# Two graph layers on one core: the end of layer one rewoven with the first tiles of layer two, one flag in place of two, and the last layer's normalisation divided among three engines

## The chip, the cores and the metric

The kernel runs on one core of a Trainium2 chip. A core has five engines with queues of their own: TensorE (PE; its weight loads are listed as PEld), VectorE (DVE), ScalarE (ACT), GpSimd (POOL) and SyncE (SP), which here issues transfers. An engine executes its instructions in order, and engines wait for one another only at semaphores. The metric is the device time of one execution in microseconds (us), lower is better; the kernel before is given by the median of three runs.

## The reference

There are N = 6250 nodes with 128 features, and E = 206250 edges sorted by their target `dst`, each with 128 features. Cut to what is computed:

```python
# layer one
e_sum = segment_sum(edge_attr, dst); cnt = segment_sum(1, dst)
e_agg = e_sum / max(cnt, 1)
h = relu(concat([x, e_agg, u]) @ W1 + b1)            # 384 -> 256
x = layernorm(x + h @ W2 + b2)                       # 256 -> 128
# layer two
agg = segment_sum(x[src], dst)
h = relu(bn(((1 + eps) * x + agg) @ W1 + b1))        # 128 -> 128
h = bn(h @ W2 + b2) + x
out = layernorm(x + h)
```

## The kernel before, in words

Nodes are held as 49 tiles of 128 (`TILES`), in 7 blocks of 7 tiles (`BT`, `NBLK`). Four stages follow each other.

**Edge stage.** 101 units of 2048 edges (`UNITS`) stream in through a ring of four buffers; SP loads a unit when its buffer's matmuls are done. For each unit DVE makes a one-hot matrix (`hot`, line 866), ACT widens it (`expand`, 638), PE multiplies it with the edge rows (`products`, 1227 and 1230), ACT copies the sums (`copy_unit`, 645), PE turns and places them (`turned`, 1242 and 1243), and DVE adds them into `acc` (`add`, 879). Line 1014's `side_work` hangs other DVE work behind some units: there the sortedness of `dst` and the windows are checked (lines 1046 to 1071), and the first flag, `missed`, goes DVE, PE (line 1359, after unit 11), DVE.

**Blocks of layer one.** When the units of a block are in, its chain runs, a step every so many units later, written by hand: `behind(u, k)` names the block whose units ended k units ago, and each engine has a `layer0(u)` with its steps. The order is: `turn_counts` (PE 1250), `count_degrees` (DVE 887), `sum_tiles` and `spread_degrees` (PE 1258, 1270), `edge_means` (DVE 901), `find_starts` and `read_starts` (PE 1262, DVE 907), `load_sources` (seven indirect gathers by POOL, 572), `turn_rows` (PE 1277) and `copy_turned` (ACT 657), four pieces of `hidden` (PE 1289 for the x part, 1291 for the edge part) and `relu` (ACT 666), `outs` (PE 1298), `split_sources` and `mask_half` (DVE 913 to 928), `spread_slots` (PE 1309) and `copy_slots` (ACT 673), `add_residual`, `row_stats`, `row_moments` (DVE 938, 945, 953), `root` (ACT 680), `row_scales` (DVE 960), `normalize` (ACT 685), `high_part` (ACT 691) and `low_part` (DVE 967). Blocks 0 to 5 run beside later units. Behind the last unit every engine reads the flag `missed` and steps over the code for it. Then block 6 runs its whole chain alone (PE lines 1390 to 1403, ACT 755 to 763, DVE 1118 to 1137); in its middle a second flag, `general`, is made and read.

**Tiles of layer two.** The gather of neighbours is a product with counts. For each tile DVE compares sources with numbers (`tile_lo`, line 297, 8192 wide; `tile_hi`, line 305), PE builds counts (`tile_build`, 322), ACT evacuates them in eight groups (`tile_evacuate`, 333), PE multiplies the counts with all nodes (`tile_sum`, 351, woven into the next tile's build), and ACT, DVE and POOL put the sums together (360, 366, 369, 374, 377). `over_tiles` unrolls the first and last tiles and loops over the rest. Before the loop DVE does, in this order: `tile_lo(0)`, a wait for block 6's `hidden`, `tile_hi(0)`, block 6's steps, a wait for its slots. PE's first build waits for the same slots.

**Last layer.** For each block: `second_turn` (PE 1408, ACT 768), `second_hidden` (PE 1415), `second_relu` (ACT 777), `second_out` (PE 1424), then on DVE the sum with the residual (1180), statistics (1185, 1189), after ACT's root (814) a reciprocal (1192) and seven normalisations (1195), and SP stores the block. POOL makes the residual rows x + b (`residual`, 556). ACT's order is `second_relu(b+1)`, `second_turn(b+2)`, root(b); DVE finishes block b before it begins b+1.

Of the kernel before, what the change touches and what calls it, by code (L numbers as in the profile page):

```python
# [33 lines left out]
N = 6250  # L34
# [18 lines left out]
BT = 7  # L53
# [14 lines left out]
SMALLS = 15  # L68
SLOTW = 2 * PAIRS
# [5 lines left out]
def build(nc, x, src, dst, attr, glob, w1a, b1a, w2a, b2a, gin_eps, w1b, b1b, g1, be1, m1, v1,  # L75
# [4 lines left out]
    with ctx:  # L80
# [10 lines left out]
        mlp = ring[:, RING * 1024:RING * 1024 + 4 * BLK].rearrange("p (a c) -> p a c", a=4)  # L91
# [3 lines left out]
        dst_f = index[:, 2, :].rearrange("p (g j) -> p g j", j=EPP)  # L95
        rel16 = index[:, 3, :].bitcast(BF16)[:, 0:NG * EPP]
# [3 lines left out]
        hi_hot = both[:, 0:PT].bitcast(BF16).rearrange("p (b g h q) -> p b g h q", b=2, g=PAIRS // Q, h=TILES)  # L100
# [54 lines left out]
        misses = sb("misses", [P, 4])  # L155
        early = sb("early", [1, NBLK - 1])
        bad = sb("bad", [P, 2])
        flags_i = sb("flags_i", [1, 2], I32)
# [27 lines left out]
        start_ps = hid_ps[0][:, 0:BT]  # L186
        total_ps = hid_ps[1][:, 0:P]
        bias_ps = psC[3][:, NG:NG + 3]
        miss_ps = psC[3][:, NG + 4:NG + 5]
        bad_ps = psC[0][:, 0:1]  # L190
# [4 lines left out]
        def row(name):  # L195
# [3 lines left out]
        dst_in, x_in, weights_in, small_in, padded, stored, x_again = (  # L199
            sem(n) for n in ("dst_in", "x_in", "weights_in", "small_in", "padded", "stored", "x_again"))  # L200
# [10 lines left out]
        misses_made, miss_mm, missed_ready, bad_made, bad_mm, general_ready = (  # L211
            sem(n) for n in ("misses_made", "miss_mm", "missed_ready", "bad_made", "bad_mm", "general_ready"))
        hot16_ready, onehot_ready, seg_mm, seg_copied, seg_turned, group_added = (
            sem(n) for n in ("hot16_ready", "onehot_ready", "seg_mm", "seg_copied", "seg_turned", "group_added"))
        L0, REDO = ({n: sem(f"{pre}_{n}") for n in (
            "deg_mm", "deg_read", "rdeg_ready", "totals_mm", "totals_ready", "start_mm", "start_ready", "spread_mm",
            "eT_ready", "xT_mm", "xT_ready", "h_mm", "h_ready", "y_mm", "y_read", "resid_ready", "stats_ready",
            "mv_ready", "std_ready", "rstd_step", "rstd_ready", "normed", "hi_copied", "split_done",
            "sources_in0", "sources_in1", "mask_step", "masks_made", "slot_mm", "slot_ready")}
            for pre in ("first", "redo"))  # L220
        L1 = {n: sem(f"second_{n}") for n in (
            "xT_mm", "xT_ready", "h_mm", "h_ready", "y_mm", "y_read", "resid_ready", "stats_ready", "mv_ready",
            "std_ready", "rstd_ready", "normed")}
# [3 lines left out]
        general_z, src_in, x1_stored, idx_copied, idx_seen, redo_left, general_left, acc_staged = (  # L227
# [155 lines left out]

        def over_tiles(eng, body):

            twos = (TILES - 4) // 2
            for t in range(2):
                body(t, t)
            with eng.Fori(0, twos) as i:
# [1103 lines left out]
```

## Time and profile before

| | |
|---|---|
| runs | 798.06, 802.05, 809.88 us; median 802.05 |
| the profiled execution | 799.81 us, its span 797.3 us |
| busy share of the span | PE 88%, DVE 67%, ACT 62%, POOL 27% |
| moved by DMA | 117.27 MB, most of it edge rows, 1024 KB a unit |
| indirect gathers | 49, 5.6 us each from issue to landing |

The span is the time between the first and the last record of the profiled execution. Rows of the timeline merge like instructions that follow each other: start, length, engine, line, operation, tiles and count, and in brackets how long the engine had been idle and what ended that. Rows of windows give the busy time of engines between two times of the span, and the clock that was granted to TensorE as a share of full speed (1.00 is 2.4 GHz, 0.50 is 1.2 GHz). Times of a row are read as positions in the span. Matmul records overlap, so the step between two such rows tells more than one row's length.

### The profile page before, as it was taken

To read this page: it belongs to the slowest core of one execution; us is meant where nothing else is said; L and a number is where in the kernel's file an instruction comes from. 1 tells how busy PE (TensorE), PEld (TensorE's weight loads), DVE (VectorE), ACT (ScalarE), POOL (GpSimd) and SP (SyncE) were. 2 spreads that over 40 slices of the span, in tenths; PEclk is the share of its full clock that TensorE was granted. 3 is DMA by queue.
4 is the path that set the end of the run, shared out by engine and by line. 5 is a ranking of instruction groups with operands and counts; after the bars stand their busy time and mean duration, and the time that the engine had idled before them with its cause. 6 is when DMAs were issued, how large, how long until landed. Compare 5 with 4: busy or idle time off the path is not lost.

```text
span 797.3 us, 36441 instructions
## 1 busy us (share of the span) xinstructions
PE 698.9 (88%) x15918; PEld 587.9 (74%) x15918; DVE 533.5 (67%) x859; ACT 495.7 (62%) x813; POOL 212.5 (27%) x187
## 2 busy tenths in 40 slices
PE   1797998989898989673999999999999999999862
PEld 1576776777777676552998998989998989988652
DVE  5554344455445453446889888988988988984297
ACT  1422335354545445415888988988998998898341
POOL 6220200304040404050133233233233233322231
PEclk9957899999999999866999999999999999999996
DMA  9997999999999999100000000000000000000022
GB/s 287 335 347 285 371 332 384 356 370 365 369 368 360 365 357 379 68 11 2 5 1 0 0 0 0 0 0 0 0 0 0 0 0 0 0 1 3 2 78 84
DMA packets 65675, 117.27 MB, mean 147 GB/s; under 512 B 3891, under 2 KB 11149, under 8 KB 65585
## 3 DMA queue, kind: packets, MB, share of 16 engines
q1 hardware_dynamic: 64033, 114.63, 40.9%
q0 software_dynamic: 1568, 1.61, 0.7%
q8 instruction: 52, 0.85, 0.4%
q14 instruction: 22, 0.18, 0.1%
HBM read 113.03 MB, written 4.03 MB: 147 GB/s over the span
## 4 chain that ended last, share of the span: by engine, by line
PE 73%; DMA 10%; DVE 9%; issue 3%; ACT 2%; POOL 1%; DVEq 0%; SPq 0%; POOLq 0%
PE psC L351 34%; PE psB L322 11%; PE psB L1227 11%; DMA ring<-in_edge_attr 9%; PE psC L1242 3%; PE psC L1298 2%; PE psB L1289 2%; PE psB L1291 2%; PE psC L1243 2%; PE psB L1230 2%; DVE zn L1195 1%; DVE stats L1185 1%; DVE zn L840 1%; ACT xn L685 1%; POOL sources L572 1%
## 5 line engine op out<-in xcount | busy, mean ns | idle before, releaser
L333 ACT ACTIVATE acc<-psB 128x784 f16<-128x784 f32 x392 | 311.7, 825 | 38.9 <-PE psB L322 36.0
L351 PE MATMUL psC<-acc 64*128 64x256 f16 x4802 | 324.5, 271 | 0.0
L297 DVE TENSOR_TENSOR ring<-zn,lo_iota 128x8192 bf16<-128x8192 bf16 x49 | 218.7, 4464 | 38.0 <-PE psB L322 37.4
L351 PEld LDWEIGHTS psC<-acc 64*128 64x128 f16 x4802 | 218.6, 95 | 18.4 <-issue 0.2
L374 POOL TENSOR_TENSOR sources<-sources 128x128 f32<-128x128 f32 x49 | 90.5, 1846 | 267.9 <-DVE sources L369 267.9
L638 ACT ACTIVATE onehot<-hot 128x512 f32<-128x512 bf16 x101 | 68.0, 675 | 142.6 <-DVE hot L866 142.5
L322 PE MATMUL psB<-index,ring 64*128 64x49 bf16 x6272 | 145.5, 185 | 11.0 <-ACT acc L333 6.8
L322 PEld LDWEIGHTS psB<-index,ring 64*128 64x128 bf16 x6272 | 132.6, 94 | 29.0 <-ACT acc L333 13.1
L1227 PE MATMUL psB<-ring,onehot 128*32 128x128 f32 x3232 | 121.1, 294 | 21.9 <-DMA ring<-in_edge_attr 11.2
L879 DVE TENSOR_TENSOR acc<-acc,psC 128x140 f32 x101 | 30.4, 301 | 158.7 <-PE psC L1243 155.6
L1227 PEld LDWEIGHTS psB<-ring,onehot 128*32 128x32 f32 x3232 | 90.7, 117 | 44.9 <-issue 23.6
L572 POOL DMA_INDIRECT sources<-src_pad,start_i x49 | 52.9, 1080 | 251.2 <-DVE start_i L907 210.9
L305 DVE TENSOR_TENSOR index<-zn,hi_iota 128x3136 bf16<-128x3136 bf16 x49 | 87.3, 1782 | 5.7 <-PE psB L1291 5.7
L866 DVE TENSOR_TENSOR hot<-index,win 128x512 bf16<-128x512 bf16 x101 | 50.8, 503 | 0.8 <-issue 0.2
L1242 PE MATMUL psC<-place,seg 128*128 128x70 f32 x202 | 44.8, 306 | 1.1 <-ACT seg L645 1.1
L645 ACT ACTIVATE seg<-psB 128x129 f32<-128x129 f32 x101 | 27.4, 271 | 24.9 <-PE psB L1230 24.3
L1243 PE MATMUL psC<-place,seg 128*128 128x70 f32 x202 | 41.5, 289 | 0.0
L1230 PEld LDWEIGHTS psB<-ones,hot 128*128 128x128 bf16 x404 | 21.3, 119 | 23.5 <-issue 23.3
L556 POOL TENSOR_TENSOR yn<-xn,row_bc 128x896 f32<-128x896 f32 x14 | 29.1, 2087 | 30.1 <-DVE zn L1195 20.6
L1242 PEld LDWEIGHTS psC<-place,seg 128*128 128x128 f32 x202 | 33.0, 205 | 1.3 <-issue 1.1
L1243 PEld LDWEIGHTS psC<-place,seg 128*128 128x128 f32 x202 | 33.1, 206 | 0.0
L1230 PE MATMUL psB<-ones,hot 128*128 128x1 bf16 x404 | 29.5, 177 | 1.2 <-issue 1.2
(164 smaller groups left out, 611.5 us busy)
## 6 DMA issues: line engine op xcount, KB each, us to landing
ring<-in_edge_attr SPq DMA_DIRECT2D x100, 1024.0 KB, 9.1
out_rows<-zn SPq DMA_DIRECT2D x6, 448.0 KB
src_pad<-in_src SPq DMA_DIRECT2D x1, 805.5 KB
sources<-src_pad,start_i POOLq DMA_INDIRECT x49, 5.6
zn<-in_dst SPq DMA_DIRECT2D x1, 768.0 KB
ring<-in_edge_attr SPq DMA_DIRECT2D x1, 512.0 KB, 5.4
ring<-in_edge_attr SPq DMA_DIRECT2D x2, 256.0 KB, 6.6
w1a_s<-in_L_gnn_W SPq DMA_DIRECT2D x1, 384.0 KB, 4.7
```

Of the source, the lines that this page charges most:

```text
L297: nc.vector.tensor_tensor(out=lo_hot[:, tb, :, :, :], in0=tile_of(slot, t)[:, 0:PAIRS].rearrange("p (g q) -> p g q", q=Q).unsqueeze(2).to_ ...
L305: nc.vector.tensor_tensor(out=hi_hot[:, tb, :, :, :], in0=tile_of(slot, t)[:, PAIRS:SLOTW].rearrange("p (g q) -> p g q", q=Q).unsqueeze(2) ...
L322: last = nc.tensor.matmul(psB[g % 2][:, n, k * TILES:(k + 1) * TILES], lo_hot[half, tb, pair // Q, :, pair % Q], hi_hot[half, tb, pair // ...
L333: nc.scalar.activation(counts16[:, tb, :, 2 * GP * g:2 * GP * (g + 1)].rearrange("p h (k n) -> p h k n", n=2), psB[g % 2][:, :, 0:GP * TIL ...
L351: last = nc.tensor.matmul(psC[2 * tb + r][:, 0:2 * D], counts16[half, tb, h, :], x16[half, h, :, :].rearrange("p a f -> p (a f)"), start=( ...
L374: nc.gpsimd.tensor_tensor(out=sums[:, tb, 0:D], in0=sums[:, tb, D:2 * D], in1=sums[:, tb, 2 * D:3 * D], op=ALU.add).then_inc(pair_added, 1)
L572: nc.gpsimd.indirect_dma_start(sources[:, b % 2, t, :], None, src_pad, bass.IndirectOffsetOnAxis(start_i[:, c:c + 1].bitcast(U32), 0)).the ...
L638: nc.scalar.activation(onehot[:, u % 2, :, :, :], hot16[:, u % NHOT, :, :, :].rearrange("p h w j -> p h j w"), ACT.Copy).then_inc(onehot_r ...
L1227: nc.tensor.matmul(seg_ps[u % 2][h * WIN:(h + 1) * WIN, 0:D], onehot[:, u % 2, h, j, :], edges[:, u % RING, h, j, :], start=(j == 0), stop ...
L1230: last = nc.tensor.matmul(seg_ps[u % 2][:, D:D + 1], hot16[:, u % NHOT, :, :, j].rearrange("p h w -> p (h w)"), ones16[:, 0:1], start=(j = ...
L1242: nc.tensor.matmul(turn_ps[u % 2][:, 0:SPAN], seg[:, u % 2, 0:D], place[:, :], start=True, stop=True)
L1243: nc.tensor.matmul(turn_ps[u % 2][:, SPAN:2 * SPAN], seg[:, u % 2, D:D + 1].to_broadcast([P, P]), place[:, :], start=True, stop=True).then ...
```

## The change

- **One flag.** The flag `missed` and its branch behind the last unit are gone; `general` becomes `slow`, made once from all checks, and one general path stands at the program's end. PE's matmul for `missed` and its wait after unit 11 are gone. The checks hang behind units 5, 7, 9, 11, 13, 15 and 20, where they were at 5 to 10 and 12.
- **Blocks beside units.** Several steps of `layer0` move by a few units: `hidden` to k = 6 and 7, `outs` to 8 and 9, `add_residual` to 9, statistics to 10, masks to 11 and 12, `root` and `row_scales` to 12, `spread_slots`, `copy_slots`, `normalize` and `high_part` to 14, `low_part` to 15.
- **Block 6.** Its x rows are turned beside unit 99 (k = 11 of block 5), and `hidden` is cut in an x part and an edge part; the x parts run while degrees are read. Its gathers and residual have no flag before them. DVE does `tile_lo(0)` after the starts, `low_part(5)`, `tile_hi(0)`, the flag, then block 6's residual, statistics and scales, normalises 3 of 7 tiles itself (ACT 4), `tile_lo(1)`, `low_part(6)`; after the flag is read `tile_hi(1)`, `split_sources` and the masks, then `tile_lo(2)`. PE builds tile 0 before the slots of block 6, which come behind tile 1's build. ACT evacuates four groups of tile 0, normalises block 6, evacuates the other four.
- **Tiles.** POOL adds one operation to each tile, x + b into `xn`, behind `tile_z`'s second. The first three tiles are unrolled (two before); buffers of `lo_hot` and `hi_hot` change places.
- **Last layer.** POOL's residual of 7 tiles is gone; DVE's sum reads `xn`. ACT normalises 6 of 7 tiles, DVE one. `second_out(0)` goes ahead of the last `tile_sum`, and DVE's sum and statistics of block 0 go beside that. Products of layer two alternate between two pairs of banks.

The core of the diff:

```diff
+            for b in range(NBLK):
+                load_sources(L0, b)
+                if b + 2 < NBLK:
                     first_residual(L0, b + 2)
...
@@ tile_z (POOL)
+            nc.gpsimd.tensor_tensor(out=tile_of(xn, t), in0=tile_of(xn, t), in1=row_bc[:, 2, :], op=ALU.add
+                                    ).then_inc(L1["resid_ready"], 1)
...
@@ ACT, behind the units
             b = NBLK - 1
             copy_totals(L0, b)
-            copy_turned(L0, b)
             for i in range(4):
                 relu(L0, b, i)
-            copy_slots(L0, b)
+            tile_evacuate(act, 0, 0, range(4))
             root(L0, b)
-            normalize(L0, b)
+            normalize(L0, b, LATE)
             high_part(L0, b)
+            tile_evacuate(act, 0, 0, range(4, PAIRS // GP))
...
+            def second_norms():                      # ACT
+                for b in range(NBLK):
+                    if b + 1 < NBLK:
+                        second_relu(b + 1)
+                    if b + 2 < NBLK:
+                        second_turn(b + 2)
+                    root(L1, b)
+                    act.wait_ge(L1["rstd_ready"], b + 1)
+                    for t in range(BT - 1):
+                        last = nc.scalar.activation(zn[:, b * BT + t, :], yn[:, b % 2, t, :], ACT.Identity,
+                                                    bias=shifted[:, t:t + 1], scale=rstd[:, t:t + 1])
+                    last.then_inc(L1["normed"], 1)
...
@@ DVE, behind the units
             count_degrees(L0, b)
+            edge_means(L0, b)
+            read_starts(L0, b)
...
+            nc.vector.tensor_reduce(out=bad[:, :], in_=misses[:, :], axis=AX.X, op=ALU.add).then_inc(bad_made, 1)
...
+            tile_lo(dve, 0, 0)
+            for u in range(UNITS, READY[-1] + 16):
+                layer0(u)
+            dve.wait_ge(L0["slot_ready"], NBLK - 1)
+            tile_hi(dve, 0, 0)
             dve.wait_ge(bad_mm, 1)
+            nc.vector.tensor_copy(flags_i[0:1, 0:1], bad_ps[0:1, 0:1]).then_inc(slow_ready, 1)
+            add_residual(L0, b)
+            row_stats(L0, b)
+            row_moments(L0, b)
+            row_scales(L0, b)
...
+            for t in range(LATE, BT):
+                last = nc.vector.tensor_scalar(xn[:, b * BT + t, :], ...)
+            tile_lo(dve, 1, 1)
+            low_part(L0, b)
+
+            def second_add(b):
+                yb = yn[:, b % 2, :, :]
+                dve.wait_ge(L1["y_mm"], b + 1)
+                dve.wait_ge(L1["resid_ready"], BT * (b + 1))
+                if b >= 2:
+                    dve.wait_ge(L1["normed"], b - 1)
+                    dve.wait_ge(L1["late_normed"], b - 1)
...
+            def second_norms():                      # DVE
+                for b in range(NBLK):
+                    if b + 1 < NBLK:
+                        second_add(b + 1)
+                        second_stats(b + 1)
+                    second_scales(b)
+                    if b + 1 < NBLK:
+                        row_moments(L1, b + 1)
...
+                    if is_number(t, 0):              # DVE, body of the tiles
+                        split_sources(L0, NBLK - 1)
+                        for a in range(2):
+                            mask_half(L0, NBLK - 1, a)
...
@@ PE, behind the units
             pe.wait_ge(group_added, UNITS)
+            pe.wait_ge(L0["xT_ready"], b + 1)
             turn_counts(L0, b)
+            for i in (2, 3):
+                hidden_x(b, i)
             sum_tiles(L0, b)
             spread_degrees(L0, b)
+            pe.wait_ge(L0["slot_ready"], b)
+            for i in (0, 1):
+                hidden_x(b, i)
             find_starts(L0, b)
+            pe.wait_ge(L0["eT_ready"], b + 1)
+            for i in range(4):
+                hidden_e(L0, b, i)
...
             outs(L0, b, 0, BT)
-            spread_slots(L0, b)
-            pe.wait_ge(L0["slot_ready"], NBLK)
+            tile_build(pe, 0, 0)
...
             def second_out(b):
                 pe.wait_ge(L1["h_ready"], 2 * b + 2)
-                if b:
-                    pe.wait_ge(L1["y_read"], b)
+                if b >= 2:
+                    pe.wait_ge(L1["y_read"], b - 1)
...
+            def second_rest():
+                for b in range(1, NBLK):
+                    second_hidden(b)
+                    if b + 1 < NBLK:
+                        second_turn(b + 1)
+                    second_out(b)
```

## Rows read from the trace of the kernel before

**Rows 1.** Windows: window, length; busy us (count) of PE, PEld, DVE, ACT, POOL; clock

```profile
68.10:72.00 3.90, 3.90 (x50) 3.26 (x54) 0.40 (x2) 0.95 (x2) 0.00 (x0) 0.50 0.06 18
...
331.80:387.90 56.10, 30.65 (x441) 23.90 (x443) 32.89 (x61) 24.81 (x43) 11.23 (x7) 0.70 0.03 6
387.90:738.60 350.70, 349.22 (x10633) 314.67 (x10629) 304.98 (x187) 314.11 (x427) 110.90 (x94) 1.00 0.00 0
...
753.20:792.90 39.70, 22.81 (x133) 17.68 (x131) 36.32 (x168) 11.70 (x25) 10.44 (x5) 0.86 0.23 70
```

**Rows 2.** Timeline, PE in the edge stage: start, length, then the instruction

```profile
68.09 0.59 PE L1359 MATMUL psC<-bad,ones 128*128 128x1 f32 x2 [4.37 <-DVE bad L1067]
```

**Rows 3.** Timeline between the last unit and tile 2: DVE, PE, POOL

```profile
331.50 0.29 DVE L879 TENSOR_TENSOR acc<-acc,psC 128x140 f32 x1
...
341.67 0.23 DVE L887 COPY deg<-psC 128x4 f32<-128x4 f32 x2 [2.20 <-issue]
...
346.14 4.43 DVE L297 TENSOR_TENSOR ring<-zn,lo_iota 128x8192 bf16<-128x8192 bf16 x1 [0.58 <-DVE flags_i L1127]
356.24 1.79 DVE L305 TENSOR_TENSOR index<-zn,hi_iota 128x3136 bf16<-128x3136 bf16 x1 [5.67 <-PE psB L1291]
360.45 0.39 DVE L913 TENSOR_SCALAR hi_i<-sources 128x448 int32<-128x448 int32 x1 [2.42 <-DMA sources<-src_pad,start_i]
...
372.19 1.09 DVE L967 SCALAR_TENSOR_TENSOR acc<-xn,acc 128x896 f16<-128x896 f32 x1 [3.85 <-ACT acc L691]
...
387.92 0.69 PE L322 MATMUL psB<-index,ring 64*128 64x49 bf16 x32
...
347.05 4.34 POOL L572 DMA_INDIRECT sources<-src_pad,start_i  x1 [0.30 <-issue]
...
356.68 2.17 POOL L572 DMA_INDIRECT sources<-src_pad,start_i  x1 [0.30 <-issue]
```

**Rows 4.** Windows of DVE alone: split and masks; then residual to scales

```profile
360.40:364.30 3.90, 3.81 (x7) 1.00 0.00 0
364.30:368.40 4.10, 3.57 (x19) 0.61 0.02 4
```

**Rows 5.** Windows of PE alone: half a block's hidden; the last block's start

```profile
97.70:100.90 3.20, 3.20 (x11) 1.00 1.05 361
342.00:351.50 9.50, 8.26 (x27) 0.50 0.02 4
```

**Rows 6.** Timeline, prices: seven transposes; seven normalisations; eight groups of a tile

```profile
80.06 0.93 PE L1250 MATMUL psC<-ident,acc 128*128 128x128 f32 x7
...
334.57 2.80 ACT L685 ACTIVATE xn<-yn,shifted,rstd 128x128 f32<-128x128 f32 x7 [0.47 <-DVE shifted L962]
...
372.06 5.83 ACT L333 ACTIVATE acc<-psB 128x784 f16<-128x784 f32 x8
```

**Rows 7.** Timeline of the last layer: DVE's first block, ACT, PE

```profile
753.26 1.15 DVE L1180 SCALAR_TENSOR_TENSOR yn<-yn,psC 128x512 f32<-128x512 f32 x2 [5.74 <-PE psC L1424]
754.45 1.45 DVE L1185 BATCH_NORM_STATS2 stats<-yn 128x6 f32<-128x128 f32 x7
...
758.92 1.15 DVE L1180 SCALAR_TENSOR_TENSOR yn<-yn,psC 128x512 f32<-128x512 f32 x2
...
756.76 1.32 ACT L777 ACTIVATE ring<-psB,fold 128x448 f32<-128x448 f32 x2
...
761.37 1.73 PE L1424 MATMUL psC<-w2b_s,ring 128*128 128x128 f32 x14
...
782.80 3.32 PE L1424 MATMUL psC<-w2b_s,ring 128*128 128x128 f32 x14 [3.53 <-DVE yn L1180]
```

**Rows 8.** Timeline of the tile loop around one hand-over: DVE, POOL

```profile
646.78 4.43 DVE L297 TENSOR_TENSOR ring<-zn,lo_iota 128x8192 bf16<-128x8192 bf16 x1 [0.83 <-PE psB L322]
...
644.33 1.94 POOL L374 TENSOR_TENSOR sources<-sources 128x128 f32<-128x128 f32 x1 [4.82 <-DVE sources L369]
646.47 0.45 POOL L377 TENSOR_TENSOR zn<-zn,sources 128x128 f32 x1 [0.20 <-POOL sources L374]
```

More of the change, by code:

```diff
@@ L68 @@
 SMALLS = 15
+EARLY = 3
+LATE = 4
 SLOTW = 2 * PAIRS
@@ L327, in tile_build, with tile_evacuate @@
                     also(g)
-        def tile_evacuate(act, t, tb):
+        def tile_evacuate(act, t, tb, groups=range(PAIRS // GP)):
             act.wait_ge(summed, t + 1)
-            for g in range(PAIRS // GP):
+            for g in groups:
                 act.wait_ge(built, 8 * t + g + 1 + 2 * 8)
@@ L795, in _ @@
                 tile_sums_act(act, TILES - 1, 0)
-            with act.If(general != 0):
+                second_norms()
+            with act.If(slow != 0):
+                sweep_act(act, SW[0])
+                for b in range(NBLK):
+                    copy_turned(REDO, b)
+                    for i in range(4):
+                        relu(REDO, b, i)
+                    root(REDO, b)
+                    normalize(REDO, b)
                 sweep_act(act, SW[1])
@@ L1150, in body @@
+            with dve.If(slow == 0):
                 def body(t, tb):
-                    if is_tile(t + 1):
+                    if is_number(t, 2):
+                        dve.wait_ge(L0["slot_ready"], NBLK)
+                    if is_tile(t + 1) and not is_number(t, 0):
                         tile_lo(dve, t + 1, 1 - tb)
@@ L1447, in _ @@
                 second_turn(1)
+                second_out(0)
                 tile_sum(pe, TILES - 1, 0)
                 pe.wait_ge(z_ready, TWO + TILES)
-            with pe.If(general != 0):
+                second_rest()
+            with pe.If(slow != 0):
+                pe.wait_ge(L0["slot_ready"], NBLK - 1)
+                sweep_pe(pe, SW[0], 16)
+                pe.wait_ge(SW[0]["added"], NG * TILES)
+                for b in range(NBLK):
+                    turn_counts(REDO, b)
+                    spread_degrees(REDO, b)
+                    pe.wait_ge(REDO["eT_ready"], b + 1)
+                    if b == 0:
+                        pe.wait_ge(x_again, 32)
+                    turn_rows(REDO, b)
+                    for i in range(4):
+                        hidden(REDO, b, i)
+                    outs(REDO, b, 0, BT)
+                pe.wait_ge(REDO["normed"], NBLK)
                 sweep_pe(pe, SW[1], 16 * EPP)
@@ L1459, in _ @@
                 second_turn(1)
-            for b in range(NBLK):
-                if b + 1 < NBLK:
-                    second_hidden(b + 1)
-                if b + 2 < NBLK:
-                    second_turn(b + 2)
-                second_out(b)
+                second_out(0)
+                second_rest()
 _INS = ['x', 'src', 'dst', 'edge_attr_128', 'L0_gnn_u', 'L0_gnn_W1', 'L0_gnn_b1', 'L0_gnn_W2', 'L0_gnn_b2',
```

498 lines of the change are left out of this document (221 added, 277 removed).

## The prediction, made blind

> **What bounds the kernel now.** I read the chain of waits first, to cut the span at places where its kind changes, then windows over the pieces, then the timeline of each engine at the two seams. Four stages come out. Up to 331.8 us the edge rows stream in. That stage has a hole: from 68.1 to 72.0 the DMA share is 0.06 (the figure behind the clock), because PE stood 4.37 us for the matmul of the flag `missed` behind DVE's checks and the ring was not freed [rows 1, 2]. From 331.8 to 387.9 block 6 runs alone: 56.1 us in which PE has 30.7 us of work and DVE 32.9; nobody is full, so the order of the chain sets the time [rows 1]. From 387.9 to 738.6 PE is busy 349.2 of 350.7 us: tiles at about 7.4 us, bound by PE, which the change leaves alone [rows 1]. From 753.2 to 792.9 DVE is busy 36.3 of 39.7: the last layer is seven DVE periods of 758.92 - 753.26 = 5.66 us [rows 1, 7]. What the change is worth is decided in the second and the fourth stage.
>
> **Edge stage.** Without PE's wait the hole at 68.1 closes: DMA gets back at most the 3.9 us of that window. The checks still cost DVE their time, but with a unit or more between them. I take 3.5 (0 to 4). At its end, `hidden` and `outs` of block 5 come one or two units earlier; one half of `hidden` (3.2 us, [rows 5]) leaves PE's queue behind the last landings and one turn of seven (0.93, [rows 6]) enters it, so at most 2.3; I take 1.5 (0 to 3). The other moved steps lie beside a DMA stream that is full, and are costed at nothing; should the bunched ACT steps at k = 14 (2.80 for normalising, and about as much again for slots and high part) starve the ring, the 3.5 is where it would be seen. Together **-5** (0 to -7).
>
> **Block 6 and the first tiles.** I count from A, the end of the last addition (331.50 + 0.29, [rows 3]). Before, tile 2's build begins at 387.92, which is A + 56.1 [rows 3]; from there tiles run at PE's pace in both kernels. The new order, in us after A, at full clock, where DVE's queue is the spine:
> - second mask half 1.1 (four such operations are some 2.2 of the 3.9 of [rows 4]), then PE's slots of block 5 and seven transposes of counts (0.6, an estimate below the turns, and the turns' 0.9, [rows 6]): 2.8. The branch at which DVE spent 2.20 us there is gone [rows 3].
> - degrees, four small operations at some 0.2 like the first [rows 3], 0.7: 3.5. PE then has two x parts (half the matmuls of a 3.2 window: 1.6, [rows 5]), and totals and spread (seven turns and a little, less what overlaps degrees): 5.6. Edge means 1.15, the shape of DVE's 896-wide sums [rows 7]: 6.8.
> - PE's other two x parts begin before the means end; starts and the checks for the flag, small operations again, 1.6: 8.4. `tile_lo(0)` 4.4: 12.8. `low_part(5)` 1.1: 13.9. `tile_hi(0)` 1.8: 15.6 [rows 3].
> - meanwhile PE does four edge parts (3.2) and `outs` (twice the matmuls of the last layer's out, at most 3.5, [rows 7]) and is done at about 14.8, ahead of DVE: costed at nothing, its cover being the 8.4 to 15.6 of DVE's three operations.
> - residual, statistics, moments 3.3 of the 4.1 window [rows 4]: 18.9. ACT has by then done four groups of tile 0 (half of 5.83, [rows 6]): no wait. Root and scales, three short ones, 0.9: 19.9; three normalisations by DVE, at ACT's price of 0.4 each at most 1.2 [rows 6], taken as 0.9: 20.8.
> - `tile_lo(1)` 4.4: 25.2; `low_part(6)` 1.1 (ACT needs 1.6 for four normalisations and about 1.1 for the high part from 19.9 on, so it waits for nothing): 26.2; the flag's load and branch between nothing and the 2.20 of the old one [rows 3], nearer to nothing as no code is skipped, 0.6: 26.8; `tile_hi(1)` 1.8: 28.5; split and masks 3.9 [rows 4]: 32.4; `tile_lo(2)`, `tile_hi(2)` 6.2: **38.5**.
>
> Tile 1's build with tile 0's sum runs from 28.5 for about 8 us, then the slots: done near 37.5, just under this. So 56.1 - 38.5 = 17.6 us are won at best. Two things take from it. **Gathers.** POOL's seven issues begin at 7.9. One that met `tile_lo` took 4.34 us, one that met `tile_hi` 2.17, and the split waited 2.42 us for the data [rows 3]. In the new order `tile_lo(0)`, `tile_hi(0)` and `tile_lo(1)` all stand across them. With one issue behind each, the last is out between A + 26 and A + 29, and data 1.6 us later (360.45 against 356.68 + 2.17), so between none and 2.5 us after the split wants them: I take 1.5. The Trainium skill ("SBUF — State Buffer", section "SBUF: two separate sides") has it that a GpSimd transfer's descriptors can't be written while VectorE holds the port that both share; the row of 4.34 us agrees, and by that rule the upper end applies. **Clock.** Before, PE waited for the branch and then ran from 342.0 to 351.5 at a granted 0.50 [rows 5]. Now it is idle about 2 us at A and then nearly gapless. At half speed the spine's PE terms (about 4 us) would cost up to 4 more; I take 1. Sum: **-15** (-10 to -18).
>
> **Tile loop.** POOL's 49 new additions cost 0.45 us each when alone [rows 8]. POOL is idle 4.82 us in each tile. Against DVE: in its loop DVE waits 0.83 us for PE before each `tile_lo` [rows 8], so 0.45 fits. Taken at nothing; the cover is that wait. Without it: 46 x 0.45 = 20.7 us. The bound below is nothing, since PE sets the pace.
>
> **Last layer.** Here I read the new orders against each other. ACT: relu(b+1), turn(b+2), root(b), then six normalisations of b, which wait for DVE's scales(b). DVE: sum(b+1) and statistics(b+1) *before* scales(b). The sum needs `second_out(b+1)`, and that needs relu(b+1), which stands on ACT behind the normalisations of b-1. So normalise(b-1), relu(b+1), out(b+1), sum(b+1), statistics(b+1), scales(b), normalise(b) is one chain with nothing beside it. Its period: 1.32 + 1.73 + 1.15 + 1.45 [rows 7] + 0.4 (reciprocal and shift) + 2.4 (six sevenths of 2.80, [rows 6]) + 0.25 for the six hand-overs = **8.7 us** against 5.66. Before, relu and out lay beside DVE's work. Counted from PE's first `second_hidden` (738.6): DVE's first sum began at 753.26, +14.6, behind an out of 1.73 [rows 7], which so began at +12.9; now the last `tile_sum` ends 1.7 later because `second_out(0)` stands ahead of it, and the branch ahead of the last layer, some 0.5, is gone; so relu(1) ends at about +14.1, the first normalisations at +21.4, five periods later +64.9, the last root, scales and normalisations 3.2: +68.1. Before, it ended at 792.9 - 738.6 = +54.3. That is **+14** (13 to 15). DVE's first sum beside the last `tile_sum` and the missing residual on POOL win nothing, as neither lies on this chain.
> To that comes the clock. A block gives PE an out of 1.73 [rows 7], a hidden of 1.6 (half the matmuls of a 3.2 window, [rows 5]) and turns of 0.93 [rows 6], 4.3 us: it idles 1.4 of each 5.66 now. After 3.53 us of idleness the last out took 3.32 us, where another took 1.73 [rows 7]. In the new chain PE idles some 4.4 us of every 8.7. Each out of blocks 1 to 6 at the lower level adds 1.6. A slow out is followed by slow hidden and turns, so PE is then idle for only some 2 us, and may be back at full clock for the next: about every second, **+5** (0 to +9.6).
>
> **Sum.** -5 - 15 + 14 + 5 = -1 us on the profiled 799.8, so 798.8. The median of the runs is 2.2 above the profiled execution; I carry that over: **801**. What is gained at one seam is lost at the other.
>
> **The rivals.**
> - *The last layer is pipelined after all*: if scales(b) did not come behind sum(b+1), ACT would bound it at relu 1.32, copies 1.1, root 0.3, normalising 2.4: 5.1 a block, and the end comes 8 us earlier than now. For it: that is what dividing the work is for. Against: the order in the text. -5 - 15 - 8: **774**.
> - *TensorE stays at 1.2 GHz* at both seams: four more at the first (-11), all six outs slow (+9.6), edge stage -4: **811**. For it: the two slow stretches in [rows 5, 7]. Against: a clock of 0.86 on average in the present last layer, with the gaps of 1.4 us, is nearly full [rows 1]. The Trainium skill ("TensorE: Matmul & The Clock Gate", section "HAM oscillation") says that bursts of matmuls between long waits start at half rate every time; by that rule every out is slow, which is this case. [Rows 7] agree for the one out that followed a long gap.
> - *POOL's new addition delays `tile_lo`* in every tile: slower. It decides if DVE's 0.83 us of slack is not there, that is if the addition takes the port ahead of `tile_lo` and then another operation does too. 801 + 20: **821**. For it: `tile_z`'s first operation takes 1.94 us in the loop where 0.45 is its price alone, so the two engines do exclude each other [rows 8]. Against: that slack.
>
> **Chances.** The forecast's case 0.66, pipelined 0.12, low clock 0.12, port 0.05, the rest 0.05 on both sides. The forecast's own terms span 790 to 811; with the low clock case the range is **788 to 813**, leaving out the first and the third rival. Two per cent is 16 us, about what a measurement of this kernel can tell from no change. Faster by more (under 786): 0.13. Slower by more (over 818): 0.09. Within: 0.78.
>
> **What would show it.** Edge: no hole near 68, the last addition some 5 us earlier. First seam: tile 2's build 38 to 42 us after the last addition; split waiting for gathers or not. Loop: DVE still waiting for PE before `tile_lo`. Last layer: ACT's relu at a step of 8.7 to 10.3, DVE waiting for PE before its sum and ACT for DVE before normalising, outs of 1.73 or 3.3. I am wrong if that step is under 6, or if tile 2 does not begin earlier.

## The result and the profile after

The changed kernel takes **822.36 us** in the median (820.75 to 826.21) against 801.43 of the kernel before on the same chip: a ratio of 1.0254 (95% interval 1.0211 to 1.0298), slower. The forecast was 801, at most 813. The profiled execution took 823.13 us with a span of 821.3, which is 24.0 more than before. By stage, cut at the same events in both traces:

| stage | before | after | difference | forecast |
|---|---|---|---|---|
| edge stage, to the end of the last addition (A) | 331.8 | 348.2 | +16.4 | -5 |
| first seam, A to tile 2's build | 56.1 | 40.9 | -15.2 | -15 |
| tile loop, to PE's first `second_hidden` | 350.7 | 350.9 | +0.2 | 0 |
| last layer, to the last normalisation | 54.3 | 77.0 | +22.7 | +14 and +5 |

Windows of the kernel after: window, length; busy us (count) of PE, PEld, DVE, ACT, POOL; clock, DMA share, GB/s.

```profile
60.00:80.00 20.00, 17.63 (x282) 14.68 (x275) 8.67 (x16) 6.34 (x14) 0.00 (x0) 0.67 0.98 350
100.00:300.00 200.00, 179.54 (x2890) 142.86 (x2889) 82.37 (x275) 86.97 (x196) 34.82 (x32) 0.93 0.96 332
...
311.50:314.00 2.50, 2.41 (x23) 2.08 (x27) 1.64 (x3) 0.67 (x2) 0.97 (x1) 0.66 1.05 385
...
348.20:389.00 40.80, 27.03 (x448) 21.61 (x448) 32.20 (x52) 23.73 (x40) 18.42 (x7) 0.79 0.04 7
389.00:740.00 351.00, 349.33 (x10630) 314.51 (x10630) 304.95 (x187) 313.93 (x425) 319.21 (x141) 1.00 0.00 0
...
750.00:816.90 66.90, 37.65 (x143) 28.00 (x143) 23.67 (x119) 30.59 (x72) 1.32 (x3) 0.67 0.14 42
```

The same windows of the kernel before, for the edge stage:

```profile
60.00:80.00 20.00, 15.25 (x258) 12.47 (x251) 9.68 (x25) 6.01 (x14) 0.00 (x0) 0.71 0.80 287
100.00:300.00 200.00, 181.70 (x3140) 143.18 (x3142) 95.17 (x297) 95.52 (x220) 37.72 (x34) 1.00 1.02 363
```

Past A the windows only confirm the table: in the seam DVE is busy 32.2 of 40.8 us, its work of before in less time [rows 1]; the tile loop is PE's (349.3 of 351); in the last layer nobody is full and the clock is 0.67 [rows 1: 0.86]. The news is in the edge stage. The hole of [rows 1, 2] is closed (60 to 80 us: 350 GB/s for 287). But from 100 to 300 us the stream falls from 363 to 332 GB/s, and TensorE's granted clock from 1.00 to 0.93. PE's waits say how the roles changed. After, from 72 to 330 us (waiting instruction, what it waited for: us, times, longest):

```profile
PE psB L1243 <- issue: 12.4, 20, 1.4
PE psC L1258 <- ACT seg L665: 9.5, 6, 2.8
...
PE psB L1243 <- DMA ring<-in_edge_attr: 0.2, 1, 0.2
...
SPq L436 <- PE psB L1246: 173.5, 62, 6.3
```

Before, the same window:

```profile
PE psB L1227 <- DMA ring<-in_edge_attr: 11.2, 19, 1.1
PE psB L1227 <- issue: 6.5, 10, 1.6
...
PE psC L1242 <- ACT seg L645: 1.1, 1, 1.1
...
SPq L417 <- PE psB L1230: 174.5, 68, 4.4
```

(The last row of each is from 100 to 300 us: SP's loads waiting for a free ring buffer.) Before, PE waited 11.2 us for edge rows; after, 0.2. It waits 9.5 us for ACT's copy of the sums, a load waits up to 6.3 us for a buffer, and in 200 us 62 loads wait and start, not 68. PE's largest wait after, 12.4 us, stands under `issue`, that is, with no cause that the profile names. At one of the longest (1.05 us, to 163.06) the unit's rows had landed 3.8 us earlier, and ACT's widening of the one-hot had just ended, behind DVE's moved residual and statistics; but e1 below has 11.2 us of such waits and loses nothing. The last of the six waits for ACT, as the timeline shows it (ACT, then PE):

```profile
306.66 0.97 ACT L693 ACTIVATE zn<-psB 128x512 bf16<-128x512 f32 x2
307.50 2.79 ACT L705 ACTIVATE xn<-yn,shifted,rstd 128x128 f32<-128x128 f32 x7
310.33 0.95 ACT L713 ACTIVATE acc<-xn 128x896 f16<-128x896 f32 x1
311.18 0.26 ACT L665 ACTIVATE seg<-psB 128x129 f32<-128x129 f32 x1
...
311.59 0.41 PE L1258 MATMUL psC<-place,seg 128*128 128x70 f32 x2 [2.45 <-ACT seg L665]
```

This is the bunch at k = 14: 4.5 us in which ACT doesn't copy. PE stands 2.45 us behind it and then runs at a granted 0.66 [the window from 311.5 to 314].

The first seam, as [rows 3] show it before (DVE, POOL, PE):

```profile
347.87 0.29 DVE L901 TENSOR_TENSOR acc<-acc,psC 128x140 f32 x1
...
369.56 4.42 DVE L308 TENSOR_TENSOR ring<-zn,lo_iota 128x8192 bf16<-128x8192 bf16 x1
...
378.94 0.39 DVE L935 TENSOR_SCALAR hi_i<-sources 128x448 int32<-128x448 int32 x1 [2.26 <-DMA sources<-src_pad,start_i]
...
369.44 8.06 POOL L596 DMA_INDIRECT sources<-src_pad,start_i  x1 [0.30 <-issue]
...
389.05 0.61 PE L333 MATMUL psB<-index,ring 64*128 64x49 bf16 x32 [2.73 <-issue]
```

The tile loop, where [rows 8] stood (DVE, POOL):

```profile
640.59 4.42 DVE L308 TENSOR_TENSOR ring<-zn,lo_iota 128x8192 bf16<-128x8192 bf16 x1 [0.84 <-PE psB L333]
...
640.66 4.66 POOL L396 TENSOR_TENSOR xn<-xn,row_bc 128x128 f32 x1
```

The last layer, where [rows 7] stood (DVE, ACT, PE):

```profile
767.74 1.15 DVE L1133 SCALAR_TENSOR_TENSOR yn<-xn,psB 128x512 f32<-128x512 f32 x2 [6.25 <-PE psB L1435]
...
770.79 2.41 ACT L796 ACTIVATE zn<-yn,shifted,rstd 128x128 f32<-128x128 f32 x6 [5.44 <-DVE shifted L984]
773.11 1.32 ACT L783 ACTIVATE ring<-psB,fold 128x448 f32<-128x448 f32 x2
...
783.24 1.32 ACT L783 ACTIVATE ring<-psB,fold 128x448 f32<-128x448 f32 x2
...
774.48 3.36 PE L1435 MATMUL psC<-w2b_s,ring 128*128 128x128 f32 x14 [3.46 <-ACT ring L783]
```

Read in the order of time this is the forecast's chain: normalising (770.79), relu (773.11), out (774.48), then DVE's next sum, each waiting for the one before. Its step is 783.24 - 773.11 = 10.13 us.

### The profile page after: what moved, and what is told of

It is laid out like the page before. It is cut to its first block, busy times and chain, and to the rows that moved or that the text cites. A ratio compares the mean times of both kernels' runs of the same rounds, so it can differ in the third digit from the quotient of the medians.

```text
span 821.3 us, 36573 instructions
## 1 busy us (share of the span) xinstructions
PE 720.9 (88%) x15916; PEld 605.4 (74%) x15916; DVE 516.0 (63%) x825; ACT 512.3 (62%) x852; POOL 412.5 (50%) x229
## 4 chain that ended last, share of the span: by engine, by line
PE 81%; DVE 6%; ACT 5%; issue 4%; DMA 2%; POOL 1%; DVEq 0%; SPq 0%; ACTq 0%; POOLq 0%
PE psC L366 32%; PE psB L1243 14%; PE psB L333 10%; PE psC L1258 4%; PE psC L1259 3%; PE psB L1298 3%; PE psB L1246 3%; PE psC L1318 2%; PE psB L1303 2%; ACT zn L796 2%; PE psB L1435 1%; POOL sources L596 1%; DMA sources<-src_pad,start_i 1%; DVE zn L862 1%; DVE stats L967 1%
## 5 line engine op out<-in xcount | busy, mean ns | idle before, releaser
L396 POOL TENSOR_TENSOR xn<-xn,row_bc 128x128 f32 (+1 forms) x49 | 211.3, 4311 | 0.0
L1243 PE MATMUL psB<-ring,onehot 128*32 128x128 f32 x3232 | 127.2, 304 | 18.8 <-issue 17.1
L1243 PEld LDWEIGHTS psB<-ring,onehot 128*32 128x32 f32 x3232 | 95.6, 121 | 40.9 <-issue 35.6
L596 POOL DMA_INDIRECT sources<-src_pad,start_i x49 | 58.4, 1191 | 133.6 <-DVE start_i L929 120.8
L580 POOL TENSOR_TENSOR yn<-xn,row_bc 128x896 f32<-128x896 f32 x7 | 14.6, 2086 | 140.3 <-ACT xn L705 128.7
L1258 PE MATMUL psC<-place,seg 128*128 128x70 f32 x202 | 47.0, 318 | 9.5 <-ACT seg L665 9.5
L1259 PE MATMUL psC<-place,seg 128*128 128x70 f32 x202 | 43.2, 299 | 1.1 <-issue 1.1
L888 DVE TENSOR_TENSOR hot<-index,win 128x512 bf16<-128x512 bf16 x101 | 43.2, 429 | 0.7 <-DVE w2b_s L1050 0.2
L1258 PEld LDWEIGHTS psC<-place,seg 128*128 128x128 f32 x202 | 34.6, 215 | 9.9 <-issue 9.8
L1246 PEld LDWEIGHTS psB<-ones,hot 128*128 128x128 bf16 x404 | 21.4, 119 | 25.6 <-issue 25.6
L796 ACT ACTIVATE zn<-yn,shifted,rstd 128x128 f32<-128x128 f32 x42 | 16.9, 480 | 32.2 <-DVE shifted L984 32.2
```

The lines of the kernel that those rows point to most:

```text
L396: nc.gpsimd.tensor_tensor(out=tile_of(xn, t), in0=tile_of(xn, t), in1=row_bc[:, 2, :], op=ALU.add).then_inc(L1["resid_ready"], 1)
L596: nc.gpsimd.indirect_dma_start(sources[:, b % 2, t, :], None, src_pad, bass.IndirectOffsetOnAxis(start_i[:, c:c + 1].bitcast(U32), 0)).the ...
L1243: nc.tensor.matmul(seg_ps[u % 2][h * WIN:(h + 1) * WIN, 0:D], onehot[:, u % 2, h, j, :], edges[:, u % RING, h, j, :], start=(j == 0), stop ...
L1258: nc.tensor.matmul(turn_ps[u % 2][:, 0:SPAN], seg[:, u % 2, 0:D], place[:, :], start=True, stop=True)
L1259: nc.tensor.matmul(turn_ps[u % 2][:, SPAN:2 * SPAN], seg[:, u % 2, D:D + 1].to_broadcast([P, P]), place[:, :], start=True, stop=True).then ...
```

## The experiments

Each ratio is to the kernel before, run on the same chip. "Last addition" is its end in the one profiled execution; "last layer" runs from PE's first `second_hidden` to the end of ACT's last normalisation.

| kernel | ratio [95%] | last addition | last layer |
|---|---|---|---|
| the change | 1.0254 [1.0211, 1.0298] | 348.2 | 77.0 |
| e1_old_k | 1.0019 [0.9991, 1.0048] | 329.7 | 74.5 |
| e2_act_spread | 1.0240 [1.0173, 1.0307] | 345.6 | 76.9 |
| e3_pe_spread | 1.0130 [1.0089, 1.0170] | 335.5 | 73.1 |
| e11_act_spread | 1.0149 [1.0127, 1.0172] | 343.4 | 74.0 |
| e4_tail_swap | 0.9921 [0.9875, 0.9966] | 344.7 | 49.9 |
| e5_warm | 1.0167 [1.0054, 1.0280] | 340.8 | 73.2 |
| e6_flag_later (on the kernel before) | 0.9968 [0.9933, 1.0003] | 330.0 | 54.2 |
| e7_best | 0.9859 [0.9773, 0.9945] | 335.1 | 61.4 |
| e8_wide | 1.0202 [1.0103, 1.0301] | 361.6 | 58.5 |
| e9_both | 0.9752 [0.9679, 0.9826] | 327.3 | 50.5 |
| e10_wide | 0.9757 [0.9688, 0.9827] | 332.5 | 50.1 |

The change, e4 and e5 share their first stage to the letter, and it ends at 348.2, 344.7 and 340.8. So one profile tells ten microseconds of the edge stage, not three; for less I use the ratios. What differs between the three is PE's clock. Windows from 72 us to the last addition, of e5, e4, the change and, with the moved steps put back, e1:

```profile
72.00:340.80 268.80, 239.10 (x3954) 188.86 (x3951) 115.05 (x376) 120.23 (x272) 50.40 (x47) 0.97 0.96 337
72.00:344.70 272.70, 242.72 (x3948) 192.00 (x3947) 115.75 (x376) 120.39 (x271) 50.33 (x47) 0.96 0.95 328
72.00:348.20 276.20, 248.59 (x3975) 196.98 (x3966) 115.17 (x376) 121.15 (x273) 50.36 (x47) 0.93 0.94 327
72.00:329.70 257.70, 236.39 (x3960) 187.00 (x3955) 120.21 (x376) 119.79 (x272) 52.29 (x47) 0.98 0.98 348
```

The same code idles 29.7, 30.0 and 27.6 us, but its matmuls take 239 to 249 us as the granted clock goes from 0.97 to 0.93. e1, e7 and e9 share the edge stage with the steps put back; there PE idles 21.3, 25.3 and 19.9 us of that window and is busy 236.4, 237.8 and 235.4. On the average of three executions each, the moved steps make the last addition 13.9 us later, 6.9 by idleness and 7.0 by slower matmuls.

**e1_old_k: the moved steps put back in blocks 0 to 4**, in words:

```diff
-  PE hidden k = 6, 7; outs 8, 9; slots 14
+  PE hidden k = 7, 8; outs 10, 11; slots 12
-  ACT relu 6, 7; root 12; slots, normalize, high_part all at 14
+  ACT relu 7, 8; slots 12; root 14; normalize 16; high_part 17
-  DVE residual 9; stats, moments 10; masks 11, 12; scales 12; low 15
+  DVE masks 9, 10; residual 11; stats 12; moments 13; scales 15; low 18
```

> The changed kernel, but the steps of blocks 0 to 4 stand at the units where the kernel before had them (block 5 keeps its new places, which the first seam needs). The last addition ends at 348.2 us in the changed kernel and at 331.8 in the one before; unit by unit, 2.3 to 2.7 us are lost in each of six blocks. Theory 1 (PE: hidden and outs in four units in a row) and theory 2 (ScalarE: slots, normalising and high part in one unit, which delays the segment copy that PE waits for) both say that the moved steps cost it: last addition at 333 to 336 (block 5 still loses some 2.6), the time 808 to 811 us. Theory 3 (the loss comes from something else that changed, such as the flag's new place or a lower TensorE clock): last addition stays at 346 to 349, time 820 to 824. First seam, tile loop and last layer as in the changed kernel under all three.

The last addition came at 329.7 and the median at 802.96, both below what was expected: block 5, which kept its new places, lost nothing that shows. Theory 3 is out: the moved steps cost the edge stage its time, and the rest of the change costs it nothing that one profile can tell. The size is 18.5 us by the two profiles, 18.8 by the two ratios, and 13.6 by the ratios of e4 and e9 below, which differ by the same steps. From 100 to 300 us (windows, then the loads' wait, then PE's wait without a named cause, this one from 72 to 330 us):

```profile
100.00:300.00 200.00, 183.00 (x3125) 145.55 (x3127) 94.45 (x297) 95.55 (x219) 38.66 (x33) 0.98 1.02 361
...
SPq L442 <- PE psB L1258: 173.6, 68, 4.4
...
PE psB L1255 <- issue: 11.2, 18, 1.8
```

The stream is back at 361 GB/s, the longest wait for a buffer at 4.4 us and the loads at 68.

**e2_act_spread, e3_pe_spread, e11_act_spread: which of the moves.** All in blocks 0 to 4 of the changed kernel, in words; e3 also moves DVE's steps by up to two units.

```diff
 e2:   ACT slots 13, normalize 14, high_part 15; PE slots 13; DVE low 16
 e3:   PE hidden 7, 8; outs 10, 11; ACT slots, normalize, high_part all at 16
 e11:  ACT slots 14, normalize 15, high_part 16; PE as the change; DVE low 17
```

> The changed kernel with ScalarE's three steps of k = 14 spread over units 13, 14 and 15 in blocks 0 to 4 (slots 13, normalising 14, high part 15; PE's slots at 13, VectorE's low part at 16, one unit later each). PE's hidden and outs stay in four units in a row. Theory 2 (ScalarE's bunch): PE's waits for the segment copy shrink from 9.5 us in all to under 4, the last addition ends 8 to 12 us earlier, at 336 to 340. Theory 1 (PE's four heavy units): last addition at 346 to 349, PE's waits for the copy may shrink but DMA's rate does not rise. If both count, in between, at 341 to 345.

e2 won nothing that its two executions can tell, which read like theory 1 alone. But its PE waits, from 72 to 330 us, show a new one that I had put in myself, PE's slots ahead of DVE's masks:

```profile
PE psB L1341 <- DVE lo_m L960: 8.4, 5, 1.8
PE psC L1270 <- ACT seg L671: 3.3, 3, 1.2
```

One wait took the place of another, so e2 settles nothing.

> The changed kernel with PE's hidden and outs of blocks 0 to 4 back at units 7, 8, 10 and 11 (relu and the masks with them), while ScalarE's slots, normalising and high part still stand in one unit, now 16. Theory 1 (PE's four heavy units in a row): last addition at 336 to 340. Theory 2 (ScalarE's bunch): last addition at 346 to 349, with PE waiting for the segment copy some 2.4 us once in each block, as in the changed kernel. If both count, in between.

e3 has PE's heavy units spread and the bunch kept: last addition at 335.5, 12.7 us earlier, and a ratio between e1 and the change. Its PE still waits for the copy:

```profile
PE psC L1270 <- ACT seg L671: 6.1, 5, 1.7
```

> The changed kernel with ScalarE's three steps of k = 14 at 14, 15 and 16 in blocks 0 to 4 (low part at 17) and PE's steps all where the change put them, four heavy units in a row. In e2_act_spread PE's slots had moved to 13 and waited 6.8 us for VectorE's masks, so that run had put one wait in the place of another and could not tell what ScalarE's bunch costs by itself. Medians so far: four heavy units and the bunch 822, the bunch alone (e3_pe_spread) 811, neither (e1_old_k) 803. If the two costs add, this kernel is at 813 to 816 (ratio 1.012 to 1.017). If PE's four heavy units hide the bunch, as e2_act_spread read at face value says, 819 to 824 (ratio 1.02 to 1.027). If the bunch is the whole cause, 802 to 806; e3_pe_spread speaks against that.

e11 is the clean form of e2, and its wait for the copy is nearly gone:

```profile
PE psC L1270 <- ACT seg L671: 1.4, 2, 0.8
```

The four ratios make a square. Spreading PE's heavy units wins 0.0124 with the bunch (1.0254 to 1.0130) and 0.0130 without it (1.0149 to 1.0019). Spreading the bunch wins 0.0105 with PE's units in a row and 0.0111 with them spread. At 801 us that is 10 and 9 us, each with an interval of some 3 to 5 us. By the last additions it is 12.7 and 13.7 for PE, 4.8 and 5.8 for ACT. So both theories hold, and within the intervals the losses add; which is the larger is not settled. The corners are not one edit apart either: e3 keeps its bunch at 16 where it waits 6.1 us, not 9.5, and DVE's steps move with PE's.

**e4_tail_swap: one order on DVE in the last layer.**

```diff
+                    second_scales(b)
                     if b + 1 < NBLK:
                         second_add(b + 1)
                         second_stats(b + 1)
-                    second_scales(b)
-                    if b + 1 < NBLK:
                         row_moments(L1, b + 1)
```

> The changed kernel, but in the last layer VectorE does the scales of block b ahead of the sum and the statistics of block b+1. Theory: the serial chain (normalise, relu, out, sum, statistics, scales) sets the step of 10.13 us there, and this one order makes it serial. Then the step falls to 5.2 to 6.0 us and the last layer (76.95 us from the first second_hidden to the last normalising) becomes 50 to 56; the time 798 to 803 us. Rival: ScalarE's own load with the six normalisations is what bounds it (relu, copies, root, normalising, some 5.1 by the prediction's terms, but 7 or more if the normalisations collide with GpSimd or the clock stays low): step 7 to 9, time 806 to 816. If the order plays no part: step 10.1, time 822. Everything up to the last layer as in the changed kernel.

The timeline, ACT and then DVE:

```profile
766.58 1.32 ACT L783 ACTIVATE ring<-psB,fold 128x448 f32<-128x448 f32 x2
...
769.47 2.42 ACT L796 ACTIVATE zn<-yn,shifted,rstd 128x128 f32<-128x128 f32 x6 [0.53 <-DVE shifted L984]
771.79 1.32 ACT L783 ACTIVATE ring<-psB,fold 128x448 f32<-128x448 f32 x2
...
764.61 1.15 DVE L1133 SCALAR_TENSOR_TENSOR yn<-xn,psC 128x512 f32<-128x512 f32 x2
```

The step is 771.79 - 766.58 = 5.21 us, ACT idles 0.53 of it, and DVE's sum waits for nobody. The last layer takes 49.9 us, 27 less than after and 4.4 less than before. The order alone made it serial. The time, 796.54, is below the 798 that was expected at the least.

**e5_warm: the clock in the last layer.** 40 small matmuls of which nothing is used keep PE busy ahead of each out of blocks 2 to 6.

```diff
             def second_out(b):
-                pe.wait_ge(L1["h_ready"], 2 * b + 2)
                 if b >= 2:
                     pe.wait_ge(L1["y_read"], b - 1)
+                    for i in range(40):
+                        nc.tensor.matmul(y_ps[b % 2][0][:, 0:P], ones16[:, :], ones16[:, :], start=True, stop=True)
+                pe.wait_ge(L1["h_ready"], 2 * b + 2)
```

> The changed kernel, with 40 additional small matmuls (128x128, result overwritten) in the last layer ahead of each out of blocks 2 to 6, in the gap where PE waits for ScalarE's relu; they compute nothing that is used. Theory: the 1.46 us by which the measured step (10.13) is above the forecast 8.7 is the clock alone, since the outs of blocks 2 to 6 take 3.35 us instead of 1.73. Then with PE kept busy the outs take 1.7 to 1.9, the step falls to 8.4 to 8.8 and the last layer to 68 to 71 us from 76.95; time 813 to 817. Rival: the step is longer for another reason, such as the hand-overs or slower operations on ScalarE and VectorE: step 9.8 or more, time 819 or more.

The extra matmuls take 2.40 us and leave PE idle for 1.4 to 2.9 us ahead of the out. Only one of the five outs ran at full clock all through, and the last layer took 73.2, not 68 to 71; e3, without extra matmuls, has 73.1, so that they won anything is not shown. But both cases stand in one run (PE's outs, ACT's relus):

```profile
764.91 1.83 PE L1437 MATMUL psC<-w2b_s,ring 128*128 128x128 f32 x14 [1.40 <-ACT ring L783]
773.51 3.36 PE L1437 MATMUL psB<-w2b_s,ring 128*128 128x128 f32 x14 [2.27 <-ACT ring L783]
...
763.54 1.32 ACT L783 ACTIVATE ring<-psB,fold 128x448 f32<-128x448 f32 x2
772.14 1.32 ACT L783 ACTIVATE ring<-psB,fold 128x448 f32<-128x448 f32 x2
782.27 1.32 ACT L783 ACTIVATE ring<-psB,fold 128x448 f32<-128x448 f32 x2
```

The step is 8.60 us with the out of 1.83 and 10.13 with the out of 3.36. Both differences are 1.53: the clock on the out explains the whole rest of the step. In e11, whose last layer is that of the change, one out also ran at full clock, and the next came 8.60 us later:

```profile
769.93 1.83 PE L1447 MATMUL psC<-w2b_s,ring 128*128 128x128 f32 x14 [3.72 <-ACT ring L793]
778.53 3.32 PE L1447 MATMUL psB<-w2b_s,ring 128*128 128x128 f32 x14 [4.50 <-ACT ring L793]
```

**e6_flag_later: what the hole at 68 us is worth.** The kernel before, its flag later:

```diff
-                if u == 11:                        # PE
+                if u == 13:
                     pe.wait_ge(misses_made, 1)
...
-                if u == 12:                        # DVE
+                if u == 13:
                     dve.wait_ge(miss_mm, 1)
```

> The kernel before, with one thing changed: PE's matmul for the flag and VectorE's copy of it come two units and one unit later (after unit 13 instead of 11 and 12), so that PE doesn't stand 4.4 us behind VectorE's checks. What the hole at 68 us is worth by itself. Theory (the prediction): the hole's bytes are won for good, last addition at 327.5 to 329 instead of 331.8, time 796 to 799. Rival 1: VectorE's own checks hold the ring as long, so the hole only moves: last addition 331 to 333, time 801. Rival 2: the lead of about 4.5 us arises but is given back in the later blocks, where the stream and not PE sets the pace: last addition 329 to 332 with unit 25 earlier by 4 or more, time 799 to 802.

Products of the 61st unit in e6:

```profile
204.41 1.08 PE L1227 MATMUL psB<-ring,onehot 128*32 128x128 f32 x32
```

and of the same unit in the kernel before:

```profile
208.10 1.08 PE L1227 MATMUL psB<-ring,onehot 128*32 128x128 f32 x32
```

The lead is 4.3 us at the 26th unit, 3.7 at the 61st, and 1.8 at the 96th and at the last addition. That is what rival 2 expects, a lead of which the stream takes back about half, but the last step is less than one profile can tell. By the ratio the hole is worth 2.6 us (none to 5).

**e7_best and e9_both: both losses undone.** e9 is e1's steps with e4's order. e7 has one edit more:

```diff
+                    root(L1, b)
                     if b + 1 < NBLK:
                         second_relu(b + 1)
                     if b + 2 < NBLK:
                         second_turn(b + 2)
-                    root(L1, b)
```

> Three edits of the changed kernel together: blocks 0 to 4 with the steps at the old units (as in e1_old_k), the last layer with scales ahead of the next sum (as in e4_tail_swap), and ScalarE's root of block b ahead of relu of block b+1. If the two losses are independent, the gains add: 821.3 of span less 18.5 (last addition 329.7) less 27 (last layer 49.9) gives some 776; with the run-to-run spread of the first stage 773 to 782, time 775 to 784, a ratio of 0.965 to 0.98 to the kernel before. The root moved ahead takes ScalarE's wait of 0.53 us out of each of seven steps of 5.21 us: step 4.6 to 4.8, another 3 us at most. If the stages interfere (TensorE's clock at the seam, the ring): above 786.

> As e7_best without ScalarE's root moved ahead: blocks 0 to 4 at the old units, and the last layer with scales ahead of the next sum. In e7_best the root stood ahead of relu and waited for VectorE's moments of the same block, which put relu, out and sum behind them again (steps of 6.8 to 8.3 us). Without it the last layer should be that of e4_tail_swap: steps of 5.2 us and 49 to 51 us in all. With the last addition at 329 to 336, as in e1_old_k and e7_best: span 776 to 783, time 777 to 784, ratio to the kernel before 0.968 to 0.98. If the last layer stays above 56, the root was not what e7_best lost by.

In e7 my own edit brought a chain back. ACT's root in e7:

```profile
756.01 0.30 ACT L706 ACTIVATE std<-mv,eps_col 128x7 f32<-128x7 f32 x1 [3.29 <-DVE mv L985]
```

The relu stands behind a root that waits 3.29 us for DVE's moments, so out and sum are serial again: last layer 61.4, where 47 was expected, and the time 791.44, where 775 to 784 was. In e9 it is 50.5, and e9 takes 780.41 us, a ratio of 0.9752 [0.9679, 0.9826]: 1.7 to 3.2% below the kernel before, and some 40 us below the change by the ratios. Added up, the gains of e1 (18.8) and e4 (26.7) would be 45.5, which is within what the intervals leave.

**e8_wide and e10_wide: PE's heavy units wider still.** In blocks 0 to 4, e8 on top of e7 and e10 on top of e9, in words:

```diff
 e8:   hidden 7, 9; outs 11, 13; residual 14; normalize 19; high_part 20
 e10:  hidden 6, 8; outs 10, 12; residual 12; normalize 16; high_part 17
```

> As e7_best, but in blocks 0 to 4 PE's four heavy units stand apart, at 7, 9, 11 and 13, each with a light unit between, and what follows comes two to three units later. Theory (the ring's slack): what counts is how far PE falls behind the stream within a block. At a stream pace of about 2.7 us a unit, four heavy units in a row (4.8 + 4.8 + 3.6 + 3.1 and more) leave PE 5.5 us behind, the old 7, 8, 10, 11 some 4.5, and the wide spacing some 3.2. If the old spacing also loses by it, the last addition comes 3 to 6 us earlier than in e7_best. Rival: at the old spacing the stream itself sets the pace (its share is 1.0), and the last addition is within 2 us of that of e7_best.

> As e9_both, but in blocks 0 to 4 PE's heavy units stand one apart, at 6, 8, 10 and 12, with normalising at 16 and everything behind it where e9_both has it. (In e8_wide the normalisation had moved behind the next block's starts, and GpSimd's gathers came behind the residual load that waits for it, so that VectorE's split waited for data 5 to 7 us in four blocks; that spacing was not tested.) Theory (PE's lag behind the stream decides): the last addition comes 3 to 6 us earlier than in e9_both, time 3 to 6 us less. Rival: from the old spacing on the stream itself sets the pace, so nothing changes: last addition within 3 us, the medians within 3 us.

e8 was spoilt by a queue that I had not read. POOL's residual and DVE's split:

```profile
138.33 2.10 POOL L586 TENSOR_TENSOR yn<-xn,row_bc 128x896 f32<-128x896 f32 x1 [37.56 <-ACT xn L711]
...
154.18 0.39 DVE L945 TENSOR_SCALAR hi_i<-sources 128x448 int32<-128x448 int32 x1 [5.60 <-DMA sources<-src_pad,start_i]
```

With normalising at 19, POOL's residual stands ahead of the next block's gathers and waits for it; the gathers go out late, and DVE's split waits 20.7 us in four blocks and holds up the one-hots behind it. e10 avoids that and comes out like e9 in the time (0.9757; the medians are 0.65 us apart). Its last addition, 332.5, is 5.2 us later than e9's, more than the 3 that the rival allowed, but within the spread of one profile. So the theory has nothing for it: beyond the old spacing, no gain shows.

## Why the prediction was wrong, point by point

- **Edge stage: the step that failed.** "The other moved steps lie beside a DMA stream that is full, and are costed at nothing", with the 3.5 us of the hole as the place where the bunch would be seen. They cost 14 to 19 us (e1 by its ratio, and the averages of three executions). The cover was misjudged: the stream was full, but PE was 181.7 of 200 us busy at its side and waited for edge rows only 11.2 us from 72 to 330 us. Steps that bunch on PE or ACT use that up, and then PE sets the pace. I priced the moved steps by their sum, which hadn't changed; what counted was how many stood in a row: PE's four heavy units 10 us, ACT's three steps in one unit 9, each give or take some 4. About half of the loss is PE's idleness and half slower matmuls (6.9 and 7.0 us on average). That the idleness comes through late ring buffers, and the lower clock from the waits, is read from the traces (6.3 us, 0.93) and was not isolated; a deeper ring was not tried.
- **The hole.** It closed, and was taken at 3.5; e6 measures 2.6 by the ratio (none to 5) and 1.8 in its profile.
- **End of the stage.** 1.5 was taken for block 5's earlier steps. In e1 and e6, which differ in block 5's places, the last additions end within 0.4 us of each other: worth nothing that one profile can tell.
- **First seam: right, with small misses that cancel.** Predicted A + 41.0 (38.5, gathers 1.5, clock 1), measured A + 40.9. `tile_lo(1)` began at A + 21.4 (20.8). The flag's load and branch, taken at 0.6, cost nothing: `tile_hi(1)` began at A + 26.7 (26.8). The split waited 2.26 us for gathers (1.5). POOL's last issue took 8.06 us across `tile_lo(1)` and `tile_hi(1)` and ended at A + 29.3, just past the late end of 26 to 29. This agrees with what the Trainium skill ("SBUF — State Buffer", section "SBUF: two separate sides") says of descriptors that can't be written while VectorE holds the shared port.
- **Tile loop: right.** POOL's addition takes 4.66 us behind `tile_lo`, not 0.45, and costs nothing: DVE still waits 0.84 us for PE, the cover that was named.
- **Last layer: mechanism right, sizes short.** The chain is serial as read from the orders; its step at full clock is 8.60 against 8.7. The first normalisations ended at +23.2; the working's +21.4 is that end too, as its terms add up. They were 1.7 late, as block 1's `hidden` and the turns behind it took 2.58 and 1.70 us where the next took 1.67 and 0.93. The clock then took five steps of 1.53, so 7.7, where 5 was taken: PE idles 3.35 us or more ahead of every out of blocks 2 to 6, and every one took 3.35 or 3.36. The Trainium skill ("TensorE: Matmul & The Clock Gate", section "HAM oscillation") has bursts between long waits start at half rate each time; this trace agrees with its five outs, but in e11 and e3, with the same last layer, one out each took 1.83 after 3.72 and 3.56 us of idleness. The rival with every out slow, and a low clock at the first seam too, had 0.12. From the end of the sixth normalisations to the end of the last it took 3.1 (3.2).
- **The rivals.** The pipelined last layer did not happen, but e4 shows its price: 4.4 us less than before, not 8, as ACT's step is 5.21. POOL's addition did not delay `tile_lo`.

## What to carry to other kernels

Work hung beside a full stream is not free when the engines at its side are nearly full too: price moved steps by the longest run of them on one engine, not by their sum alone. When work is divided over engines, read the queues' orders against each other for a chain that closes through all of them, and put the short operation for which another engine waits ahead of the long one. A new place on one queue has to be read against every queue that waits for it: three of the experiments' own edits (e2, e7, e8) put in a new wait this way.

## What the hardware showed that was not expected

Two steps that slow the same stream cost as much together as apart (10 and 9 us, and 19, each within some 4), though either could have hidden the other. How long PE had idled does not tell alone how its out runs: it took 3.36 us after 2.27 in e5, but 1.83 after 1.40 there, after 2.70 in four blocks of e8 and after 3.72 in e11. And the edge stage of one and the same code ended between 340.8 and 348.2 us in three profiled executions, with a granted clock of 0.97 to 0.93 in it, while what follows it, to PE's first `second_hidden`, took 391.7 to 393.1 in all three.
